# Expert routing in two waves, the experts' middle layer made transposed, the attention's prologue among the second wave's tiles

### What does this kernel compute?

```python
x = x + _layernorm(_L0_attn_ref(_layernorm(x), guidance))
x = x + _layernorm(_L0_ffn_ref(_layernorm(x), gate_w, gate_b, w1, b1, w2, b2))   # experts
x = x + _layernorm(_L1_attn_ref(_layernorm(x), w_q, w_kv, w_out, ...))           # 16 heads of 64, causal
x = x + _layernorm(_L1_ffn_ref(_layernorm(x), ...))

# _L0_ffn_ref, E = 8 experts, D = 128, H = 512, top 2
scores = softmax(x @ gate_w.T + gate_b)
w_flat = scores where among the top 2, else 0
for i in range(E):
    wi = w_flat[:, i:i + 1]
    h = relu((x * wi) @ w1[i].T + b1[i])
    y = h @ w2[i].T + b2[i]
    out = where(wi > 0, y, out)      # the last chosen expert wins
```

### Which lines change?

- The separate block of the experts is gone; its work stands at the head of the attention's block. Routing is done twice, for tokens 0 to 2047 and 2048 to 4095, each half with its own sorted list of 23 tiles, so 46 tiles in all. On DVE both routings stand ahead of the first tile, and PE waits for both.
- The up product takes the weights as the stationary side, in four products of 128 columns each, and gives the hidden layer already transposed; the four transposes of it are gone. Bias and relu are one operation, on ACT for even tiles and on DVE for odd ones.
- The up weights (256 KB per tile), the tile's rows (64 KB) and its results (64 KB) are moved per tile by DMAs that SyncE (SP) issues, in rings of four buffers.
- The weights' split and the first sequence's prologue (gather, normalise, keys, queries, maxima) are placed by step number: the split right ahead of the tiles on DVE, the rest within steps 29 to 48 of 49.
- The loops over tiles are written out instead of being hardware loops.

```diff
-NS = NT + EXPERTS - 1
+WAVES = 2
+WT = NT // WAVES
+WE = WT * EXPERTS
+NSW = WT + EXPERTS - 1
+NS = WAVES * NSW
...
+            def along(*stages, hooks):
+                reach = max(lag for lag, _ in stages)
+                for s in range(NS + reach):
+                    for lag, f in stages:
+                        if 0 <= s - lag < NS:
+                            f(s - lag)
+                    for f in hooks.get(s, ()):
+                        f()
...   # SyncE
+                    def load_tile(k):
+                        w = k // NSW
+                        if k % NSW == 0:
+                            sp.wait_ge(q["expert_ready"], w + 1)
+                            sp.wait_ge(q[f"scattered{w}"], 16 * WT)
+                        if k >= XR:
+                            sp.wait_ge(q["xt_made"], k - XR + 1)
+                        sp.dma_start(xin[k % XR][:], sorted_x[k * P:(k + 1) * P, :]).then_inc(q[f"x_in{k % XR}"], 16)
+                        e = expert_of(k, SP_ENGINE)
+                        if k >= WR:
+                            sp.wait_ge(q["h_made"], k - WR + 1)
+                        sp.dma_start(w1b[k % WR][:], w1t[:, ds(e * HID, HID)]).then_inc(q[f"w1_in{k % WR}"], 16)
+                    def store_tile(k):
+                        sp.wait_ge(q["res_ready"], k + 1)
+                        sp.dma_start(sorted_y[k * P:(k + 1) * P, :], res[k % YR][:]).then_inc(q[f"y_out{k % YR}"], 16)
+                    along((0, load_tile), (6, store_tile), hooks={41: [lambda: copy_high(0, 0)]})
                     load_max(0, 0)
...   # DVE
+                    def relu_odd(k):
+                        if k % 2 == 0:
+                            return
+                        e = expert_of(k, DVE_ENGINE)
+                        dve.wait_ge(q["h_made"], k + 1)
+                        if k >= HR:
+                            dve.wait_ge(q["o_made"], k - HR + 1)
+                        for c in range(HC):
+                            m = slice(c * P, (c + 1) * P)
+                            last = dve.tensor_scalar(ht[k % HR][:, m], bank_h[k % 2][:, m], b1c[:, ds(e * HC + c, 1)], 0.0, ALU.add, ALU.max)
+                        last.then_inc(q["ht_odd"], 1)
...
+                    choose(0)
+                    place(0)
+                    choose(1)
+                    place(1)
+                    dve.wait_ge(q["expert_ready"], WAVES)
+                    split_weights()
+                    along((1, relu_odd), (3, bias2), hooks={
+                        29: [lambda: feed_first(0, 0)],
+                        30: [lambda: feed_second(0, 0)],
+                        31: [lambda: normalise(0, 0), lambda: feed_first(1, 1)],
+                        33: [lambda: low_x(0, 0)],
+                        35: [lambda: keys(0, 0), lambda: low_q(0, 0, 0)],
+                        36: [lambda: low_q(0, 0, 1), lambda: feed_second(1, 1)],
...
+                        **{39 + i: [lambda i=i: maxima(0, 2 * i), lambda i=i: maxima(0, 2 * i + 1)] for i in range(6)},
+                        46: [lambda: take_max(0)],
+                        48: [lambda: low_x(1, 1)],
+                    })
...   # PE
-                        pe.matmul(bank[slot][:], xt[slot][:], w1[:, ds(e * HID, HID)], start=True, stop=True).then_inc(q["h_made"], 1)
-                    def turn_h(k, slot):
-                        for c in range(HC):
-                            last = pe.transpose(bank[3 + slot][:, c * P:(c + 1) * P], hp[slot][:, c * P:(c + 1) * P], ident[:])
...
+                    def up(k):
+                        pe.wait_ge(q["xt_ready"], k + 1)
+                        pe.wait_ge(q[f"w1_in{k % WR}"], 16 * (k // WR + 1))
+                        if k >= 2:
+                            ht_wait(k - 2)
+                        for c in range(HC):
+                            m = slice(c * P, (c + 1) * P)
+                            last = pe.matmul(bank_h[k % 2][:, m], w1b[k % WR][:, m], xt[k % 3][:], start=True, stop=True)
+                        last.then_inc(q["h_made"], 1)
+                    def down(k):
+                        e = expert_of(k, PE_ENGINE)
+                        ht_wait(k)
+                        if k >= 2:
+                            pe.wait_ge(q["res_ready"], k - 1)
...
+                    for v in range(WAVES):
+                        count(v)
+                    pe.wait_ge(q["expert_ready"], WAVES)
+                    along((0, turn_tile), (1, up), (3, down), hooks={
+                        32: [lambda: turn_z(0, 0)],
+                        34: [lambda: begin_keys(0, 0), lambda: queries(0, 0, 0), lambda: queries(0, 0, 1)],
+                        36: [lambda: queries(0, 0, 2)],
+                        37: [lambda: queries(0, 0, 3)],
+                        **{39 + i: [lambda i=i: maxima(0, 0, 2 * i), lambda i=i: maxima(0, 0, 2 * i + 1)] for i in range(6)},
+                        45: [lambda: turn_max(0)],
+                        46: [lambda: turn_z(1, 1)],
+                        48: [lambda: keys(1, 1)],
+                    })
+                    pe.wait_ge(q["res_ready"], NS)
                     scores(0, 0, 0)
-                    keys(1, 1)
```

More of the change, by code:

```diff
@@ L177, in broadcast @@
             return ap.rearrange("(a n) -> a n", a=1).to_broadcast((P, n))
[L179 to L188, removed]
+        w2 = sb("w2", EXPERTS * HID)
+        b1c = sb("b1c", EXPERTS * HC)
+        b2s = sb("b2s", EXPERTS * D)
+        gw = sb("gw", EXPERTS)
+        gb = sb("gb", EXPERTS)
+        score = sb("score", NT * EXPERTS)
+        MOE_LOADS = 4
+        full = {n: sb("full_" + n, c) for n, c in [("f1", HID), ("f2", HID), ("f3", HC * D)]}
+        full["h1"], full["h2"] = w2[:, 0:HC * HID], w2[:, HC * HID:2 * HC * HID]
+        scl = {n: sb("scl_" + n, HC) for n in ["f1", "f2", "h1", "h2"]}
+        scl3 = sb("scl3", D)
         with ExitStack() as ph:
@@ L859, in program @@
             mts = sb("mts", P, F32R, ph)
-            pt0 = [sb(f"pt0{i}", QG * W, F32, ph) for i in range(2)]
+            pt0_both = sb("pt0_both", 2 * QG * W, F32, ph)
+            pt0 = [pt0_both[:, i * QG * W:(i + 1) * QG * W] for i in range(2)]
             pt1 = [sb(f"pt1{i}", QG * P, F32, ph) for i in range(2)]
@@ L872, in program @@
             rs_x = [sb(f"rs_x{i}", HALVES, F32, ph) for i in range(2)]
+            r = [{n: sb(f"r_{n}{i}", WE, stack=ph) for n in ["rank", "chosen", "key", "onehot", "tot", "acc0", "acc1", "slot"]}
+                 for i in range(WAVES)]
+            cmp_a, cmp_b = sb("cmp_a", NSW * EXPERTS, stack=ph), sb("cmp_b", WT, stack=ph)
+            e8 = {n: sb("e8_" + n, EXPERTS, stack=ph) for n in ["tiles", "acc0", "acc1", "first"]}
+            t16 = {n: sb("t16_" + n, WT, stack=ph) for n in ["max", "sum", "w", "slot"]}
+            expert_f = sb("expert_f", NSW, stack=ph)
+            expert_i = [sb(f"expert_i{i}", NSW, I32, stack=ph) for i in range(WAVES)]
+            XR, YR, HR, WR = 4, 4, 4, 4
+            xin = [sb(f"xin{i}", D, stack=ph) for i in range(XR)]
+            xt = [sb(f"xt{i}", P, stack=ph) for i in range(3)]
+            w1b = [sb(f"w1b{i}", HID, stack=ph) for i in range(WR)]
+            ht = [pt0_both[:, i * HID:(i + 1) * HID] for i in range(HR)]
+            res = [sb(f"res{i}", D, stack=ph) for i in range(YR)]
+            ys = [on, ot]
             ring = [psum(f"ring{i}", 1, ph) for i in range(3)]
@@ L879, in program @@
                      "row_ready", "gathered0", "gathered1", "feed_own", "var_y", "pow_y", "var_x", "pow_x",
-                     "dve_turn"]
+                     "dve_turn",
+                     "shifted", "exp_scores", "onehot_ready", "counts_made", "slots_ready", "ys_ready", "scattered0", "scattered1",
+                     "expert_ready", "xt_made", "xt_ready", "h_made", "ht_even", "ht_odd", "o_made", "res_ready"]
+            names += [f"x_in{i}" for i in range(XR)] + [f"w1_in{i}" for i in range(4)] + [f"y_out{i}" for i in range(YR)]
             q = {**{n: sem("c_" + n, ph) for n in names}, **tail}
@@ L930, in _, with gather @@
                 def _(pool):
-                    def gather(n, slot):
+                    def gather(n, slot, rows=NS * P):
                         if later(n, 2):
@@ L978, in attend @@
                             power(rs_y, ve_y, "var_y", b + 3, "pow_y")
-                    pool.wait_ge(sorted_stored, 48)
+                    for w in range(WAVES):
+                        pool.wait_ge(q["slots_ready"], w + 1)
+                        for j in range(WT):
+                            t = w * WT + j
+                            if j % 4 == 0:
+                                pool.wait_ge(q["ys_ready"], t + 4)
+                            pool.indirect_dma_start(out=sorted_x, out_offset=bass.IndirectOffsetOnAxis(ap=slot_i[:, t:t + 1].bitcast(U32), axis=0),
+                                                    in_=ys[w][:, j * D:(j + 1) * D], in_offset=None).then_inc(q[f"scattered{w}"], 16)
```

(142 more changed lines are left out.)

296 lines of the change are left out of this document (64 added, 232 removed).

### What did one profiled run look like?

One profiled execution on the slowest core, in us unless ns is written; L12 is line 12 of the kernel. 1 busy time (PEld: TensorE's weight loads), 2 busy tenths in 40 slices (PEclk: granted clock), 3 DMA queues, 4 the chain that ended last, 5 costly groups with the idle time before them and its releaser, 6 DMA issues. The chain is left out here.

```text
span 1170.3 us, 19222 instructions
## 1 busy us (share of the span) xinstructions
PE 975.5 (83%) x6094; PEld 838.0 (72%) x6094; DVE 746.0 (64%) x2067; ACT 395.2 (34%) x660; POOL 258.5 (22%) x404
## 2 busy tenths in 40 slices
PE   4656005999368999999999999999986999999996
PEld 2346003666367888888989888899975788888885
DVE  7777811444466777878887778888643755555553
ACT  2334001333123444433444443344423233333331
POOL 6032172111212323322322232232222000000000
PEclk9885555999768999999999999999998999999999
DMA  9200012010133210122121111211100000000000
GB/s 344 114 1 0 7 52 101 1 43 0 54 91 93 43 37 15 33 43 41 40 41 36 23 23 41 41 40 37 38 1 1 1 10 2 10 9 9 10 10 18
DMA packets 28080, 45.40 MB, mean 39 GB/s; under 512 B 3648, under 2 KB 23296, under 8 KB 26368
## 3 DMA queue, kind: packets, MB, share of 16 engines
q1 hardware_dynamic: 25984, 40.59, 13.4%
q0 software_dynamic: 2048, 4.20, 1.1%
HBM read 18.43 MB, written 9.31 MB: 24 GB/s over the span
## 5 line engine op out<-in xcount | busy, mean ns | idle before, releaser
L1056 DVE TENSOR_REDUCE mx<-ring 128x2 f32<-128x512 f32 (+1 forms) x192 | 123.2, 683 | 8.6 <-PE ring L1265 5.3
L1310 PE MATMUL ps_out<-vv,pt 128*128 128x96 f32 x512 | 100.0, 277 | 9.7 <-ACT ot L1166 9.1
L1160 ACT ACTIVATE pt<-ps_scores 128x1024 f32<-128x1024 f32 x64 | 65.6, 1025 | 108.6 <-PE ps_scores L1292 108.1
L1047 DVE SCALAR_TENSOR_TENSOR qx<-ring,qx 64x512 fp32r<-64x512 f32 x128 | 88.3, 690 | 21.2 <-ACT qx L1154 18.6
L1166 ACT ACTIVATE ot<-ps_out 128x512 f32<-128x512 f32 x64 | 38.3, 598 | 187.0 <-PE ps_out L1321 186.6
L1312 PE MATMUL ps_out<-vv,pt 128*128 128x96 f32 x512 | 99.8, 277 | 0.0
L1311 PE MATMUL ps_out<-vv,pt 128*128 128x96 f32 x512 | 99.7, 277 | 0.0
L955 POOL TENSOR_SCALAR_AFFINE_SELECT pt<-pt 128x512 f32<-128x512 f32 x64 | 41.3, 646 | 262.3 <-ACT pt L1160 262.2
L1310 PEld LDWEIGHTS ps_out<-vv,pt 128*128 128x128 f32 x512 | 79.5, 193 | 15.1 <-issue 12.5
L1154 ACT ACTIVATE qx<-ring 64x512 fp32r<-64x512 f32 x128 | 75.7, 591 | 13.1 <-PE ring L1218 11.3
L1312 PEld LDWEIGHTS ps_out<-vv,pt 128*128 128x128 f32 x512 | 78.4, 194 | 0.0
(11 more groups left out here) (297 smaller groups left out, 2600.8 us busy)
## 6 DMA issues: line engine op xcount, KB each, us to landing
qm<-qx SPq DMA_DIRECT2D x16, 1024.0 KB, 7.1
w<-in SPq DMA_DIRECT2D x2, 2048.0 KB, 15.1
sorted_x<-rows SPq DMA_DIRECT2D x1, 2496.0 KB, 12.5
xs<-in SPq DMA_DIRECT2D x4, 512.0 KB, 5.9
b1s<-in SPq DMA_DIRECT2D x1, 2048.0 KB, 17.9
full_h<-in SPq DMA_DIRECT2D x2, 1024.0 KB, 7.7
out<-xs SPq DMA_DIRECT2D x8, 256.0 KB, 2.3
sorted_y<-res SPq DMA_DIRECT2D x1, 1216.0 KB, 5.7
```

The costliest lines, as they stand in the source:

```text
L1047: last = dve.scalar_tensor_tensor(out=v[DH:P], in0=src, scalar=SCALE * SQS, in1=v[0:DH].bitcast(F32), op0=ALU.mult, op1=ALU.subtract)
L1056: dve.reduce_max(mx[:, at:at + heads], ring[(5 + m) % 3][:].rearrange("p (e j) -> p e j", e=heads), AX.X).then_inc(q["ring_read"], 1)
L1160: act.activation(pt0[g % 2][:], ps_s[:, 0:2 * 512], ACT.Exp).then_inc(q["exp_ready"], 1)
L1310: pe.matmul(first, pt0[g % 2][:, e * W:e * W + P], keys0, start=True, stop=True, skip_group_check=True)
```

### How long did it take before?

| what | before |
|---|---|
| time, three runs | 1172.62 us median (1172.46, 1172.62, 1176.34) |
| the profiled execution: span | 1170.3 us (it is one execution of these; no other time of its own is listed) |
| mean granted TensorE clock, as a share of full speed | 0.918 |
| PE, DVE, ACT, POOL busy over the span | 975.5, 746.0, 395.2, 258.5 us |
| scores ready, first step of the routing on DVE | 118.4 us |
| first expert tile's transpose on PE | 186.3 us |
| 110 to 180 us: PE, DVE, POOL busy; clock | 8.85, 30.64, 30.16 us; 0.50 |
| 195 to 302 us: PE, DVE, ACT, POOL busy; clock | 98.62, 42.21, 32.70, 14.98 us; 0.97 |
| 300 to 350 us: PE, DVE busy | 24.15, 28.10 us |
| median us to landing: 192 KB of sorted rows, 2048 KB of weights, 1024 KB of queries | 2.4, 15.1, 7.1 |

### What happened to the run time?

The kernel now needs 5.4% less time.

| | before | after |
|---|---|---|
| median of the runs, us | 1174.5 | 1109.5 (1106.6 to 1112.6) |
| ratio to before, 95% interval | | 0.946 (0.943 to 0.949) |
| span of the profiled execution, us | 1170.3 | 1110.8 (its own time 1112.57) |
| mean granted TensorE clock | 0.918 | 0.942 |
| PE busy, share of the span | 83% | 87% |

The kernel is 65 us faster by the medians. Of the 59.5 us between the two spans, 59.4 lie ahead of the attention's first scores; behind them both traces take about 823.5 us.

A forecast was written before the change was run, and what follows sets the result against it. The prediction took PE to bound the expert tiles, with latency around them. Gains of 23 - 4 + 3 + 17 = 39 us gave 1134 us, range 1116 to 1157; faster by over 0.5% had a chance of 0.92.

The forecast's parts named there:

- three stages: Between 118 us and 347 us: routing and scatter, then tiles, then prologue follow each other; what lies outside stays as it is.
- first expert tile earlier: Start of the expert stage: the first 16 scatters end under the second routing, both done near 163 us; gain about 23 us.
- given back by the weights' split: On DVE behind the routings: the split, 6 us before, delays the first odd tile and gives back about 4 us.
- tiles without the prologue: Expert tile loop: 116 us for 39 tiles becomes 113 us for 46 at 2.45 us each with waits; gain 3 us.
- the loop with the prologue in it: Tile loop: 113 us of tiles, plus about 20 us of the prologue's PE work and 3 us of waits at hooks.
- PE as the bound of the tiles: Expert tiles: PE sets the pace, 98.6 us busy of 107, at 2.97 us per tile before the change.
- Routing and scatter: Ahead of the first tile: two waves hide the first scatters under the second routing; 23 us gained, 4 given back.
- the prediction's way to slower: Tiles bound by SP's transfers and register load, or by small relus: 3.5 us per tile, 1182 us; slower given 0.05.
- Prologue: Between last expert result and first scores: 44 us, mostly latency; 20 stay in the loop, 3 waits, 4 behind; gain 17.

### Why was the prediction right in its direction and wrong in its size?

**Main cause of the result.** The change made the kernel 65 us faster (1174.5 to 1109.5 us); by the profiled executions 59.4 of 59.5 us lie ahead of the attention's first scores. It is the sum of four gains of similar order, by medians, each the difference of one kernel to the next as the parts were taken away one by one, 63.4 us in all against a kernel before of 1172.9 us in that round: the expert loop written out instead of a hardware loop, 7.9 us (1172.9 to 1165.1); the transposed middle layer with streamed up weights and bias and relu in one, 16.8 us (to 1148.3); two waves, 18.8 us (to 1129.5); the prologue woven into the tiles, 20.0 us (to 1109.5). Each size holds for this order of taking away. The second part was not split further. It makes a tile 0.42 us shorter (2.63 to 2.21 us), and four transposes per tile, put back on a PE that had no idle time, made one 0.40 us longer. So the transposes that left are about enough to explain it. That is argued from two kernels with different limits and not measured on that part alone: without the transposes the tiles of the change wait for SyncE (SP).

**Forecast: a gain of 39 us, 1134 us, range 1116 to 1157.** The direction and the three stages were right, the size was too small: the measured time lies 7 us below the range. By the profiled executions the first scores were forecast at about 307 us (347 less 39) and came at 287.4. Every term of the sum was mis-sized, all to the same side:

| term of the sum, us gained | forecast | measured in the profiles |
|---|---|---|
| first expert tile earlier | 23 | 26.5 |
| given back by the weights' split | -4 | none seen |
| tiles without the prologue | 3 (116 to 113) | 8.9 (116.6 to 107.7) |
| prologue: behind the tiles before, less what it adds to the loop and what stays behind | 17 (44 - 23 - 4) | 23.9 (43.8 - 16.6 - 3.3) |
| sum | 39 | 59.3 |

The step that failed most is the loop with the prologue in it: forecast at 113 + 20 + 3 = 136 us, measured 124.3 us (159.8 to 284.1). One step of the mechanism missed as well: the forecast took PE as the bound of the tiles, and in those without prologue it was SP.

- **Routing and scatter, forecast 23 us gained and 4 given back; measured 26.5 gained and next to nothing given back.** The mechanism was right: the first 16 scatters were issued by 156.4 us under the second routing. DVE's two routings took 20 us each, not 22, so the first tile came at 159.8 and not at 163 us. The 4 us were taken from the split's 6 us on DVE, though nothing said that DVE was needed by then. The split of the attention's weights kept DVE until 165.2 us, and then DVE still waited 1.24 us for the first odd tile's up product, so the split held nothing up. With a single wave the first tile came at 186.4 us, as before.
- **Tiles, forecast 2.45 us each for 46; measured 2.34 us (107.7 us, with the prologue put behind them).** The transposes' saving was 0.62 us by the busy time, 0.40 to 0.44 by the distance of starts. The forecast's own terms, 2.97 - 0.62 - 0.09 for the up product, give 2.26 us; it added 0.19 us for waits, with no row behind it. That the sum comes near is in part luck. The base of 2.97 us is 116 us divided by 39, and so holds the loop's drain, its slow start (granted clock 0.50 until 200 us, 14 us into the loop; in the changed kernel 1.00 from 166 us, 6 us into it) and 0.2 us per tile of the hardware loop, which the forecast never named as a gain. The up product did not get cheaper: 0.87 us from its start to the next pass before (200.75 to 201.62 us), 0.90 after. A tile without waits took PE 2.30 us in the kernel before (202.95 to 205.25 us) and 1.90 us in the changed kernel with the weights' addresses known ahead.
- **What sets the tiles' pace was named by the prediction's way to slower, with the wrong price.** SP, which moves three blocks per tile and reads the expert's number between two of them, did become the pace of the tiles that carry no prologue, but at 2.08 us per tile when regular and 2.24 us on average, not at 3.5. PE's tiles started 2.26 us apart. With the weights' addresses known ahead, PE was busy 50.00 of 50 us instead of 45.62, tiles started 1.94 us apart, and the kernel took 1098.9 us. In the steps that carry the attention's maxima the tiles start 2.61 us apart with and without the register read, so there SP's time is hidden under PE's.
- **Prologue, forecast 44 us of latency turned into 20 in the loop, 3 of waits and 4 behind it.** Measured, 3.3 us are left behind the last expert result instead of 43.8. The prologue put behind the tiles again, with two waves kept, leaves 35.7 us there: the early gathers take 7.2 us off (42.9 us with one wave) and the earlier split of the weights about 1, weaving the rest. Woven, it lengthens the loop by 16.6 us (107.7 to 124.3 us) where 23 were forecast, and one reason is the clock, which the forecast left out: behind the tiles PE does this work with waits of 5 to 6 us between its pieces, in stretches at 1.2 and at 2.4 GHz whose mean is 0.66 of full speed, and the prologue's instructions fill 18.8 us of PE; woven, the granted clock is 0.99 from 264 to 287 us, and they fill 15.1 us, with nine more of them. This agrees with the Trainium skill, page "TensorE: Matmul & The Clock Gate", section "Part 1: The HAM clock gate", which says that the slow clock is the default and that activity lifts it.
- **By medians the gain is 65 us, by the two spans 59.5.** The 5 us between lie in the spread of single executions (the profiled one of the changed kernel was its slowest, 1112.6 us), and no cause for them is known. Of the 20.0 us that weaving is worth by medians, 14.3 lie ahead of the first scores; 3.5 lie behind them, where the granted clock over the next 33 us was 0.64 with the prologue behind the tiles and 0.84 in the changed kernel. Why is open. The second sequence's keys change sides of the first scores there too, but that alone is not it: with the keys ahead of them the clock was 0.84 with the weights' addresses known ahead, and 0.65 once four transposes per tile were added, which had long ended by then.

The streamed tiles are small transfers: 64 KB took 2.9 us to land and 256 KB 3.1 us. The Trainium skill, page "DMA: Bandwidth & Descriptors", section "Measured (HBM→SBUF, 128 partitions, SWDGE, issued from GpSimd)", advises batches of 1 MiB and more for bandwidth. No run here tried larger ones. With the weights' addresses known ahead, the same sizes, issued by SP, came at 217 GB/s and left PE busy 50.00 of 50 us, so what cost time in the changed kernel was SP's own order of issues and not the size.

### What carries over to other kernels?

Give every term of a sum a row: here 0.19 us of waits per tile had none, and 4 us were charged for work of an engine that then waited anyway; both erred to the same side as the rest. A base taken as the loop's length over its count hides the loop's start, its drain and the cost of its form; set beside it the distance of starts in the middle of the loop, and the busy times of the engines. Work that ran between waits at a low granted clock is carried over too dear: the prologue filled 18.8 us of PE there and 15.1 us among the tiles. When a loop starts to stream its weights, add up the issuing queue's time per tile (issues, register reads, waits in order) as for any engine: here it, not the bytes, held PE at 45.6 of 50 us. Serial latency work of the next stage belonged among steps where PE had its own work: 35.7 us behind the tiles became 16.6 us among them and 3.3 behind.

### What did the runs show of the hardware that was not expected?

- Reading a number from SBUF into a register of SP to form an address opened a gap of 0.79 us between two issues of 0.43 and 0.34 us; without it the gap was 0.04 us.
- Four 32-bit products of 128 columns each, eight recorded passes, follow each other in 0.90 us at the full clock (192.36 to 193.26 us), though each pass is recorded with a mean of 0.28 us; four transposes take 0.43 us in the same way, and 0.86 us at half the granted clock (197.97 to 198.83 us in the kernel before). Start distances, not durations, give a pass's price.
- A hardware loop of three tiles on four engines cost about 0.2 us per tile against the same code written out (2.73 and 2.54 us apart).
- The stretch behind the first scores, the same instructions in both kernels, was 5.2 us longer where the granted clock over its first 33 us was 0.65 instead of 0.84.
